# Two quantised attentions of a 4-block transformer: VectorE's rounding and masking reordered, a residual copy moved to ScalarE, four filler matmuls fewer

**Profile.** How to read it: one execution, slowest core, us unless ns; L and a number is a source line. 1 busy time by engine, 2 the same in 40 slices (tenths; PEclk the granted TensorE clock), 3 DMA queues, 4 the chain that set the end, 5 groups by cost and what they waited for, 6 DMA issues and landing times.

```text
span 263.9 us, 5575 instructions; the slowest of 8 cores (261.0 to 263.9 us)
## 1 busy us (share of the span) xinstructions
PE 234.1 (89%) x1948; PEld 190.1 (72%) x1948; DVE 176.0 (67%) x445; ACT 156.3 (59%) x438; POOL 31.3 (12%) x70
## 2 busy tenths in 40 slices
PE   7998999989999999973975997899988898989895
PEld 4766678759999999761762886688866565769674
DVE  2455789757889988677779796423563655698620
ACT  2193478744777788445945995526390293479632
POOL 0020200032001000014114351100100101000010
PEclk9999999999999999998698599999999999999999
DMA  5999999998499999998000000000000000000000
GB/s 138 252 225 245 306 334 333 277 332 288 130 297 310 307 324 326 284 356 291 12 0 4 2 2 0 0 2 1 0 2 0 1 2 0 2 0 4 4 0 17
DMA packets 23163, 35.70 MB, mean 135 GB/s; under 512 B 1976, under 2 KB 19584, under 8 KB 22512
## 3 DMA queue, kind: packets, MB, share of 16 engines
q1 hardware_dynamic: 22720, 35.02, 43.7%
q10 hardware_dynamic: 416, 0.33, 0.5%
HBM read 35.23 MB, written 0.11 MB: 134 GB/s over the span
## 4 chain that ended last, share of the span: by engine, by line
PE 49%; issue 21%; DVE 15%; POOL 6%; ACT 5%; DMA 2%; SPq 0%; POOLq 0%; DVEq 0%; ACTq 0%
PE ring L696 8%; PE attn_out L894 7%; PE ring L883 5%; PE attn_out L841 3%; PE turned L783 3%; PE ring L874 3%; PE attn_out L858 3%; PE ring L764 2%; PE attn_out L819 2%; PE ring L703 2%; ACT P L1026 2%; PE ring L710 2%; DVE P_turned L1397 2%; POOL nrm L1134 2%; DMA ident<-in_ident_dram 2%
## 5 line engine op out<-in xcount | busy, mean ns | idle before, releaser
L1026 ACT ACTIVATE P<-ring,negm 112x112 f32<-112x112 f32 (+1 forms) x80 | 34.6, 446 | 19.6 <-DVE negm L1370 19.0
L783 PEld LDWEIGHTS turned<-ident,P 112*125 112x125 f32 (+1 forms) x208 | 30.7, 182 | 14.0 <-issue 6.1
L783 PE MATMUL turned<-ident,P 112*125 112x112 f32 (+1 forms) x208 | 35.5, 287 | 4.6 <-ACT P L1036 2.8
L1370 DVE TENSOR_REDUCE negm<-ring 112x1 f32<-112x375 f32 (+1 forms) x44 | 24.4, 562 | 7.8 <-PE ring L764 4.9
L1134 POOL TENSOR_TENSOR nrm<-mv,neghalf 112x1 f32<-112x1 f32 x11 | 6.4, 580 | 170.7 <-DVE mv L1211 170.7
L1397 DVE TENSOR_TENSOR P_turned<-turned,P_turned 125x336 f16<-125x336 f32 (+1 forms) x44 | 23.4, 532 | 4.7 <-ACT P_turned L1047 4.2
L1026 ACT ACTIVATE P<-ring,negm,dmul 112x112 f32<-112x112 f32 (+1 forms) x32 | 17.5, 560 | 8.7 <-POOL negm L1142 7.8
L1047 ACT ACTIVATE P_turned<-turned 125x336 f16<-125x336 f32 (+1 forms) x44 | 20.8, 475 | 1.3 <-PE turned L783 1.2
L756 PE MATMUL ring<-keys_context_plain,keys_self 128*112 128x375 f16 x96 | 20.0, 328 | 0.3 <-DVE keys_self L1316 0.2
L819 PEld LDWEIGHTS attn_out<-values_context,P_turned 125*128 125x128 f16 (+1 forms) x336 | 15.9, 99 | 1.5 <-DVE P_turned L1397 1.0
L1068 ACT ACTIVATE hid<-ring 128x448 f16<-128x448 f32 x16 | 8.7, 543 | 13.5 <-PE ring L883 8.9
(11 more groups left out here) (215 smaller groups left out, 541.7 us busy)
## 6 DMA issues: line engine op xcount, KB each, us to landing
late_w<-in_L_xattn_e_w_dram SPq DMA_DIRECT2D x12, 1024.0 KB, 14.6
ff_w<-in_L_xattn_e_w_dram SPq DMA_DIRECT2D x2, 1024.0 KB, 15.2
attn_w<-in_L_xattn_e_w_dram SPq DMA_DIRECT2D x2, 1024.0 KB, 9.9
late_w<-in_L_xattn_wkv_dram SPq DMA_DIRECT2D x1, 2048.0 KB, 11.3
ff_w<-in_L_xattn_ff_w_dram SPq DMA_DIRECT2D x1, 2048.0 KB, 12.6
rows<-in_rows_dram SPq DMA_DIRECT2D x1, 1232.0 KB, 16.6
ff_w<-in_L_xattn_ff_w_dram SPq DMA_DIRECT2D x1, 1024.0 KB, 18.5
attn_w<-in_L_xattn_wq_dram SPq DMA_DIRECT2D x1, 1024.0 KB, 16.3
```

The lines of the kernel that those rows point to most:

```text
L783: last = pe.transpose(TP[j % 2][0:w, i * T:(i + 1) * T], P[0:T, j % NP, i * w:(i + 1) * w], ident[0:T, 0:T])
L1026: last = act.activation(P[0:T, j % NP, cs], frm[0:T, cs], ACT.Exp, bias=negm[:, j % 4, i:i + 1], scale=scale, accum_out=sums[:, parity(L), ...
L1370: dve.tensor_reduce(negm[:, j % 4, 0:L.per], src, AX.X, ALU.max, negate=True).then_inc(s["max_done"], 1)
```

**Old kernel.**

- median of 3 runs: 266.11 us (266.07 to 266.4)
- the profiled execution: 265.7 us
- its span, slowest core (core 4): 263.9 us; all cores 261.0 to 263.9
- PE busy: 234.1 us, 89%
- DVE busy: 176.0 us, 67%
- ACT busy: 156.3 us, 59%
- POOL busy: 31.3 us, 12%
- chain that ended last: PE 49%, issue 21%, DVE 15%, POOL 6%, ACT 5%
- filler matmuls of the slots (L776): 13.1 us busy, x38, 400 ns each
- mean granted TensorE clock, by core: 0.955 to 0.974

**Reference program.**

```python
def _fq(x, delta, zp, n_bits):
    xi = _round_ste(x / delta) + zp
    xq = jnp.clip(xi, 0.0, 2.0 ** n_bits - 1.0)
    return (xq - zp) * delta

def _attn(x, ctx, wq, wk, wv, wo, bo, dq, dk, dv, dw):
    q, k, v = heads(x @ wq), heads(ctx @ wk), heads(ctx @ wv)
    sim = einsum('bhid,bhjd->bhij', _fq(q, dq, 128.0, 8), _fq(k, dk, 128.0, 8)) * SCALE
    attn = softmax(sim, axis=-1)
    out = einsum('bhij,bhjd->bhid', _fq(attn, dw, 0.0, 8), _fq(v, dv, 128.0, 8))
    return merge(out) @ wo + bo

x = _attn(_ln(x, ln1_g, ln1_b), itself, a1_...) + x
x = _attn(_ln(x, ln2_g, ln2_b), context, a2_...) + x
```

**Change tried.** In the self attention the second query projection comes ahead of the second key projection, and its rounding (`qr1`) ahead of the first scores' maximum instead of behind the key masks; the key's rounding (`kr1`) moves behind the second maximum. In the cross attention `qr` of the second half goes from slot 1 to slot 2 and the second group of query masks `qm` from slot 2 to slot 3; the residual's copy into PSUM goes from VectorE to ScalarE and from two slots past the half to four slots before the end; in slots 8 to 11 one filler matmul instead of two is issued.

```diff
--- before.py
+++ after.py
@@ -135,7 +135,7 @@
              " tp3 bits tro0 av2 te3 | seed av3 wh |",
     "wide": "q0 q1 s0 mx0 q2 s1 mx1 ex0 q3 ex1 s2 mx2 tp0 s3 mx3 rs0 te0 ex2 | tp1 av0 te1 ex3 | tp2 av1 fin0 te2 rs1 |"
             " tp3 bits tro0 av2 te3 | seed wh0 av3 wh1 |",
-    "quant": "k0 q0 k1 q1 kr1 s0 mx0 s1 mx1 v km1 qr1 ex0 rc0 ex1 s2 mx2 sp0 s3 mx3 rc1 ve tp0 ex2 sp1 te0 | ex3 rc2 tp1 av0 sp2 te1 |"
+    "quant": "k0 q0 q1 k1 qr1 s0 mx0 s1 mx1 v kr1 km1 ex0 rc0 ex1 s2 mx2 sp0 s3 mx3 rc1 ve tp0 ex2 sp1 te0 | ex3 rc2 tp1 av0 sp2 te1 |"
              " rc3 tp2 av1 sp3 te2 fin0 | tp3 av2 bits te3 tro0 | seed av3 |",
 }
 
@@ -157,7 +157,7 @@
         out += [("q", L, 0)] + ([("q", L, 1)] if L.quant else []) + [("qm", L, 0, 0)]
         if L in OPEN or L is L1A2:
             out.append(("beat", L, {L0CA: 6, L1A2: 2}.get(L, 5)))
-        later = ({1: [("qr", L, 1)], 2: [("qm", L, 0, 1)], 4: [("qm", L, 1, 0)], 6: [("qm", L, 1, 1)]} if L.quant else
+        later = ({2: [("qr", L, 1)], 3: [("qm", L, 0, 1)], 4: [("qm", L, 1, 0)], 6: [("qm", L, 1, 1)]} if L.quant else
                  {2: [("qm", L, 0, 1)], 4: [("q", L, 1)], 5: [("qm", L, 1, 0)], 7: [("qm", L, 1, 1)]})
 
         lags = ([("s", 0), ("mx", 1), ("ex", 2), ("rc", 3), ("sp", 4), ("tp", 5), ("te", 6), ("av", 7)] if L.quant else
@@ -173,7 +173,7 @@
                 out.append(("fin", L, 0))
             if n == half + 1:
                 out += [("bits", L), ("tro", L, 0)]
-            if n == (L.slots - 4 if L in (L0CA, L3CA) else half + 2):
+            if n == L.slots - 4:
                 out.append(("seed", L))
             if n == L.slots - 3:
                 out.append(("wh", L))
@@ -330,7 +330,7 @@
         self.y = self.order(lambda k, L: k == "ew")
         self.x = self.order(lambda k, L: k in ("wo", "fx"))
         self.bits = self.order(lambda k, L: k == "bits")
-        self.seeded = {who: self.order(lambda k, L: k == "seed" and (L is L1A2) == (who == "dve")) for who in ("act", "dve")}
+        self.seeded = self.order(lambda k, L: k == "seed")
         self.copied = self.order(lambda k, L: k == "ln" and copied(L))
         self.gate = self.order(lambda k, L: k == "fg")
 
@@ -533,8 +533,7 @@
 
         def wait_seeded(eng, L):
 
-            who = "dve" if L is L1A2 else "act"
-            eng.wait_ge(s["seeded_" + who], plan.seeded[who]["seed", L.name] + 1)
+            eng.wait_ge(s["seeded"], plan.seeded["seed", L.name] + 1)
 
         def wait_hT(eng, L, kind="trx"):
 
@@ -772,7 +771,7 @@
                             wait_turned(pe, j - 2)
                         if L is L1A2 or L in (L0CA, L3CA) and n >= L.slots - 5:
 
-                            for i in range(LOOP_BEATS if L is L1A2 and n < 12 else 1):
+                            for i in range(LOOP_BEATS if L is L1A2 and n < 8 else 1):
                                 pe.matmul(TP[j % 2][0:T, 0:4 * T], ident16[0:T, 0:T], causal16[:], start=True, stop=True)
                         if L.quant:
                             wait_scaled(pe, L, n)
@@ -937,11 +936,11 @@
 
                         act.wait_ge(s["stats_read"], plan.norm[key] + 1)
                         act.activation(x[:], X[0:T, 0:D], ACT.Copy).then_inc(s["x_copied"], 1)
-                    elif kind == "seed" and L is not L1A2:
+                    elif kind == "seed":
 
                         act.wait_ge(s["xb_done"], plan.xb["xb", L.name] + 1)
                         act.wait_ge(s["bits_set"], plan.bits["bits", L.name] + 1)
-                        act.activation(X[0:T, 0:D], xb[:], ACT.Copy).then_inc(s["seeded_act"], 1)
+                        act.activation(X[0:T, 0:D], xb[:], ACT.Copy).then_inc(s["seeded"], 1)
                     elif kind == "vce" and L.quant:
 
                         c, = a
@@ -1442,11 +1441,6 @@
                         else:
                             ins = dve.tensor_copy(dst, src)
                         ins.then_inc(ring_mark(key), 1)
-                    elif kind == "seed" and L is L1A2:
-
-                        dve.wait_ge(s["xb_done"], plan.xb["xb", L.name] + 1)
-                        dve.wait_ge(s["bits_set"], plan.bits["bits", L.name] + 1)
-                        dve.tensor_copy(X[0:T, 0:D], xb[:]).then_inc(s["seeded_dve"], 1)
                     elif kind == "fx" and L is L3FF:
                         dve.wait_ge(s["x_full"], plan.x[key] + 1)
                         dve.tensor_copy(x[:], X[0:T, 0:D]).then_inc(s["out_ready"], 1)
```

More of the change, by code:

```diff
@@ L487, in network @@
             "ident_in", "cols_in", "half_in", "x_in", "ctx_in", "ctok_in", "rows_in", "late_rows_in", "ones_done", "route_in", "tables_done", "rows_done", "pad_done",
-            "ring_full", "xb_done", "pool_chain", "dve_chain", "act_chain", "stats_read", "stat_done", "rstd_done", "x_full", "x_copied", "bits_set", "seeded_act", "seeded_dve", "out_ready", "xn_done", "ctok_normed",
+            "ring_full", "xb_done", "pool_chain", "dve_chain", "act_chain", "stats_read", "stat_done", "rstd_done", "x_full", "x_copied", "bits_set", "seeded", "out_ready", "xn_done", "ctok_normed",
             "part_done", "clipped", "context_clipped", "context_int", "int_done", "int_act", "q_masked", "max_done", "rq_done", "rc_done", "whole_max", "scaled_dve",
```

**Effect.** Faster: a run takes 1.0% less time than it did.

The changed kernel takes 263.56 us (median of 4 runs, 262.91 to 264.02) against 266.09 us before (265.71 to 266.4): ratio 0.9898, 95% interval 0.9865 to 0.9931, which is 1.8 to 3.6 us of 266.1. It is 2.5 us faster by the medians and 2.7 by the ratio; forecast were 264.9 us and a range down to 263.7.

What follows compares the result with a forecast made beforehand. It took ScalarE to pace the first attention and TensorE, partly at low clock, the second's loop. Terms summed to 0.9 to 2.0 us; allowing for overlap, 1.2 off 266.1 gave 264.9 us, 8 in 10 between 263.7 and 266.5.

Steps and rivals of the forecast that it cites:

- the exponentials start about 0.9 us earlier: First attention: with mask preparation behind both maxima and key rounding, ScalarE's exponentials were expected to start about 0.9 us earlier.
- Part of it is given back at the half clock: First attention: matrix work started earlier runs at half clock for longer, leaving 0.4 to 0.9 us of the gain.
- first transposes 0.5 us earlier: Second attention: first transpose group starts about 0.5 us earlier, counted as 0.2 to 0.5 us because engines are nearly balanced.
- Four fillers removed and a copy moved: Second attention: four fewer filler matmuls worth 0 to 0.3 us; residual copy moved to ScalarE about 0.3 us at the tail.
- The other side: Second attention: later masks starve fifth scores; more half clock costs about 1.5 against 0.7 us gain, 266.9 us; slower: 0.16.
- The rival: Second attention: more half clock from later masks and fewer fillers, 266.9 us; slower by over 0.2% given 0.16.
- the sum's second term: Second attention: the earlier first transposes were counted as a gain of 0.2 to 0.5 us.
- The first term: First attention: earlier exponentials, less what longer half clock takes back, were to gain 0.4 to 0.9 us.

**Why the direction was right and the size wrong.**

A core is called quiet here if TensorE's half clock (1.2 GHz) in the first attention is one stretch of 6.8 us. On the other cores it is longer (13.6 or 17 us), or a second stretch of 3.4 or 6.8 us begins late in the attention and reaches into the second one.

The kernel went from 266.09 to 263.56 us. The main cause is the new order of VectorE's steps in the two attentions. In the first, ScalarE's exponentials start 1.2 us earlier; in the second, the first transposes start 0.6 us earlier and TensorE's half clock in the loop shrinks from 6.8 to 3.4 us, which is worth more than the earlier start itself. With only the two orders changed the kernel took 263.87 us against 266.16 us of the kernel before, measured alongside (ratio 0.993, 0.9904 to 0.9956).

**First attention: the exponentials start about 0.9 us earlier. Right mechanism, term too small.** GpSimd's scaling of the first maximum had overlapped VectorE's 1.08 us mask operation and took 1.6 us; after the change it takes 0.31 us and the first exponential comes 1.2 us earlier, measured from the attention's start. The prediction described the edit loosely here: the masks stood behind both maxima before, too, and what is new is a rounding between the second maximum and the masks. One swap alone, the mask operation behind the second query's rounding, did the same (0.31 us, 1.3 us earlier, the attention on quiet cores 20.65 instead of 21.95 us). The Trainium skill, "SBUF — State Buffer", section "SBUF: two separate sides", says that VectorE operations with two SBUF inputs and GpSimd operations that read SBUF lock each other out of a shared port pair, and that the one that starts first keeps it for the whole instruction. The trace agrees with the first part (the scaling takes 1.6 us beside the masks and 0.31 without them). It doesn't show the second: GpSimd's operation is recorded as starting 0.35 us ahead of the masks and ending 0.2 us after them.

**Part of it is given back at the half clock, 0.4 to 0.9 us remain. Wrong.** Quiet cores kept their 6.8 us of half clock in the first attention and still fell from 21.94 to 22.01 us down to 20.74 to 20.90 us: 1.1 to 1.2 us came through. The other cores gained a little more. With the old order of this attention 17 of 32 cores (four kernels) weren't quiet and took 22.7 to 23.4 us for it; with the new order 18 of 32 (four kernels) weren't, and took 21.5 to 22.2 us, on average 1.4 us less. So the added stretch did not go away; with the old order it was 17 us in one piece on seven cores, with the new one 13.6 us on two. With this order alone the mean core gained 1.2 us and the kernel 1.8 us by the medians, 1.6 by the ratio (0.994, 0.9907 to 0.9973).

**Second attention: first transposes 0.5 us earlier, worth 0.2 to 0.5 us. The start was right, the step from it to the time failed.** The transposes came 0.6 us earlier. But I took the low clock of the loop as given, at a mean of 0.65, and the earlier start shortened it: 6.8 us at 1.2 GHz became 3.4. With this order alone quiet cores took 28.04 us instead of 29.82 to 29.94 (one took 29.33, which stays unexplained), 1.8 us less. That the clock carries most of it, two things show. With both orders changed, one core kept 6.8 us of half clock in the loop and took 29.64 us, where the same program took 28.03 to 28.35 us on the five cores with 3.4 us. And in a kernel with the old orders and 11 filler matmuls in TensorE's idle time: transposes no earlier (9.55 us into the attention, 9.54 before), no half clock in the loop, 28.54 us. So about 1.3 to 1.4 us hang on the clock and about 0.5 us, as forecast, on the order itself; the split is rough, since the fillers remove all the half clock in the loop and the new order half of it. On one core before, TensorE was busy for 2.89 of the first 3.40 us at the half clock, waiting for its first transposes, and the clock rose only after the next 3.40 us, all busy; on one core after, the first 3.40 us were all busy and the clock rose at their end. The Trainium skill, "TensorE: Matmul & The Clock Gate", section "What's actually happening", puts it that "the default state is throttled, and activity releases the throttle"; that activity releases it, these rows agree with.

**Four fillers removed and a copy moved: 0.3 to 0.6 us. About 0.3 us in the stage.** Quiet cores took 27.77 us with everything changed and 28.03 with the two orders alone. On the kernel's time it can't be seen: with these two edits alone it took 266.99 us against 266.34, ratio 1.002 (0.9988 to 1.0053), and its mean core took 263.15 against 263.05 us.

**The other side, more half clock from later masks and fewer fillers. It did not come.** All eight cores after show 3.4 us in the second attention's loop. The rival had the right quantity, with the wrong sign. Beside it a second stretch late in the first attention remains on half of the cores; core 4, the slowest after, had 6.8 us of it from 130.0 us and took 28.80 us for the second attention instead of 27.77.

**What failed is the sum's second term**, 0.2 to 0.5 us for the second attention: it priced the earlier start against a fixed clock, and 1.8 us were measured, 1.3 to 1.4 of them by way of the shorter half clock. The first term was also too small (0.4 to 0.9 us against 1.1 to 1.2), because the give-back at the half clock did not come.

Quiet cores gained 1.2 us in the first attention and 2.1 in the second, 3.3 us in all, and the kernel 2.5. Which core is the slowest also depends on what lies outside the two attentions. Before, in the profiled run, it was a quiet core (4, 263.9 us) that reached the first attention at 112.83 us, where the earliest did at 110.09; the two cores with 17 us of half clock started by 110.61 us and ended at 263.1 and 263.2. After, two cores end last: one with the added stretch (4, 261.1 us), and a quiet one (0, 261.0 us) that started late, at 112.43 us, and had 3.4 us more of half clock at 217 us. So the 2.5 us aren't the gain of any one core. On the mean of the eight cores the two attentions gained 1.2 and 1.8 us (22.44 to 21.24, 29.84 to 28.03). What makes a core reach the attentions late, no experiment here tests.

**What to carry to other kernels.**

When TensorE sits at its lower clock in a stage, don't price an earlier start by the wait alone: look at where the half clock begins and ends on every core, and ask whether the change could end it sooner. Here that was worth 1.3 to 1.6 us, the earlier start about 0.5. A tiny GpSimd operation on the chain should not meet a large VectorE operation; swapping two VectorE steps was worth 1.3 us in the attention. And a program on eight cores is timed by its slowest: read start, stage times and clock of all cores, since a gain on the mean core (1.0 us with the second attention's order alone) can stay hidden in the time (266.4 against 266.34 us), where the slowest core loses time elsewhere.

**What the runs showed of the hardware.**

- The granted clock in these two attentions stayed at half for 3.4, 6.8, 13.6 or 17 us at a time; the same program on another core could have twice the stretch (28.03 against 29.64 us for the second attention with both orders changed). Inside one kernel the first attention ranged from 21.94 to 23.39 us over the cores.
- In the second attention's loop 6.8 us of half clock cost 1.3 to 1.6 us over 3.4 us with the new order (29.64 against 28.03 to 28.35 us), and 1.3 to 1.4 us over none with the old one (about 29.9 against 28.54 us). With 6.8 us VectorE and ScalarE ran short of work (2.05 and 2.84 of 3.40 us busy). What the last 3.4 us cost with the new order no run shows.
- The gains of the two orders add on the mean core: 1.0 and 1.2 us alone, 2.2 together. On the slowest core (0.5, 1.6 and 1.9 us by the ratios) the intervals are too wide to tell.
- A GpSimd operation on 112x4 elements took 1.60 us where a VectorE operation on 128x896 elements with two inputs ran beside it, and 0.31 us where it didn't, on all eight cores each.
